# A decoder layer on eight cores: the first loads issued from one queue in order of need, three projections ahead of the key units, and new step orders

## The chip, the cores and the metric

The kernel runs on the eight cores of one Trainium2 chip, two sequences of the batch on each core; the cores exchange nothing. The metric is the device time in microseconds of the slowest core. Five engines work in parallel on each core: TensorE (PE, matrix multiplications and transposes), VectorE (DVE), ScalarE (ACT), GpSimd (POOL) and SyncE (SP), which in this program only issues DMAs. They meet at semaphores only.

## The reference

```python
x = x + attn(_layernorm(x), W_Q, W_K, W_V, W_O, b_Q, b_K, b_V, b_O)   # 16 heads, d 128, rotary, signed exp softmax
x = x + xattn(_layernorm(x), ctx, ...)  # fp8-rounded projections of ln(x); self attention over x (8 key groups),
                                        # and attention of the queries qx over ctx (1500 tokens), whose keys are
                                        # normalised: kx = _ln(ctx @ w_kv_x[:half].T)
x = x + ffn(_layernorm(x), ...)         # 16 experts, 4 of them chosen by a gate
...
kvx = jnp.einsum('bsi,oi->bso', cond, w_kv_x)
kx, vx = jnp.split(kvx, 2, axis=-1)
kx = _ln(kx.reshape(b, sc, g, d), kxln_w, kxln_b)
```

x is 16 x 56 x 256, the context 16 x 1500 x 256, all in float32.

## The kernel before, in words

One core has 112 rows (two sequences of 56) and two contexts of 1500 rows. The program has four phases: attention, cross (the fp8-rounded self attention and its queries), context (scores against the context, softmax, mixing with the context, projection) and experts. Per phase each engine has a list of instructions of its own. The order of these lists is written out as numbers: a step such as `project` of chunk c, `copy`, `rotate`, `turn` or `k_project` has a time (a number of chunks, or a lag behind a chunk's number), all steps of a phase are sorted by it (`in_order`), and every engine goes through the one sorted list and emits its part of each step. SyncE goes through a second sorted list of loads (`attention_loads`, `cross_loads`, `context_loads`). The numbers are no clock: only the order counts.

**Attention phase.** Twelve chunks (q, k, v of four quads of heads). For each, `project` (P in the text) is two float32 matmuls with the weights `w` (a ring of four buffers of 512 KB, L619) and one matmul that adds the bias (L623, from `b_r`, which lies in `q_lo`; two DVE instructions, L534 and L535, split it after it has landed). The product is in one of two PSUM banks; ACT's `copy` (L458) takes it out, so that chunk c + 2 can't be projected before chunk c is copied. POOL (L519, L520) and DVE (L563, L571) rotate it, PE turns it (`turn`, T, L629), ACT reads the turned block (L467).

Between these steps stand the **key units** (`k_project`, U, six matmuls at L207; 48 units in all, 24 of them in this phase). They only serve to get the sums of squares of the context's keys: product, square on ACT (L165), sum on DVE (L191), power on POOL. They need the key weights `wk` in two parts, hi and lo: DVE centres a quarter of them in place (`key_centre`, L541 to L543), ACT rounds it (`key_hi`, L451), DVE takes the rest (`key_lo`, L547). They also need the context's columns in two parts (`ctx_hi` on ACT, L158, `ctx_lo` on POOL, L172). The key weights are two loads of 512 KB into `spare` (`ctx_wk_dram`), the context's are loads of 250 KB into `stageT`. In the kernel before ACT issues both key weight loads and the first context load ahead of its first instruction, and SyncE everything else.

At the start PE does 6 short matmuls without use (`keep_busy`, L292; FILL[0]), turns the normalised x, does FILL[1] = 5 more of them, and then starts the projections.

**Context phase.** 14 chunks of 128 rows of queries: `score` (three parts, L1394), `soft` on DVE (L1333), `exp` and `scale` on ACT, `turn` (L1402, twelve transposes of the weights in three parts), `hi` (ACT, L1252) and `lo` (DVE, L1348), and for groups of chunks `mix` (four steps of 18 matmuls, L1416), `mixture` (ACT reads the mixed rows into `UT`, L1265), `out` (L1427) and `quantise` (DVE). At the end `project` c (PE, four matmuls, L1442 and L1443) multiplies with projection weights that come in 16 loads of 256 KB into six buffers; ACT (`p_hi`, L1277) and, in turns, POOL and DVE (`p_lo`, L1181) split each. A load c waits for `p_lo` c - 6, and SyncE issues loads in the one order of its list, the experts' weights (512 KB each) among them:

```python
                if step == "small":
                    sp.wait_ge(p_turned, 3 * NCHUNK)
...
                if c >= NPW:
                    done, n = p_lo_done[c % 2], (c - NPW) // 2 + 1
                    sp.wait_ge(done, n)
```

Projections 8 and on stand behind "small" in that list, so they wait until the last chunk's weights are turned.

## Time and profile before

| | |
|---|---|
| median of three runs | 395.89 us (395.23 to 398.84) |
| the profiled execution | 396.29 us, slowest core's span 394.5 us, so 1.8 us around it |
| spans of the eight cores | 387.3 to 394.5 us |
| mean granted TensorE clock | 0.972 (core 4) to 1.000 (core 2) of full |
| busy on the slowest core, core 4 | PE 371.8 us (94%), DVE 232.3 (59%), ACT 204.6 (52%), POOL 119.8 (30%) |
| the chain that ended last | PE 78%, DVE 8%, ACT 6%, DMA 5% |

A matmul's busy time reaches into its successor's, so that a row of key unit matmuls, each 0.4 us long, starts one every 0.23 us: a busy PE is one that always has something in it. What counts for the end is where PE has nothing, and where its clock is at the lower of its two levels.

### The profile page before, as it was taken

The numbers are of one execution on the slowest core, as the hardware profiler recorded it, in microseconds if no ns is written. First come the engines' busy times: TensorE is split into PE (matmuls) and PEld (weight loads), VectorE is DVE, ScalarE is ACT, GpSimd is POOL, SyncE is SP. The second block draws the span as 40 slices with busy tenths as digits, with TensorE's granted clock in tenths as the row PEclk, the third lists the DMA queues.
The fourth block names the chain that finished last, engine by engine and source line by source line (L and its number), as shares of the span: only waits on it lengthen the run. The fifth ranks groups of instructions, "written<-read, shape, count | busy, mean of one in ns | idle before, by whom it ended". The sixth has DMA issues, their size and how long they took to land.

```text
span 394.5 us, 6043 instructions; the slowest of 8 cores (387.3 to 394.5 us)
## 1 busy us (share of the span) xinstructions
PE 371.8 (94%) x2110; PEld 306.9 (78%) x2110; DVE 232.3 (59%) x597; ACT 204.6 (52%) x417; POOL 119.8 (30%) x111
## 2 busy tenths in 40 slices
PE   5799999998999999979899999999999997999996
PEld 5366776886766766667789999998999886989994
DVE  1976646653584767852654555428236572578885
ACT  1345665643767675852877477257455763131110
POOL 2333637666436544751103021012110143200000
PEclk9599999999999999998999999999999997899999
DMA  7955071830844320018497505035452359998000
GB/s 184 314 129 196 12 229 27 250 122 0 190 127 137 108 106 0 28 56 176 100 235 185 158 19 169 10 78 118 119 142 95 112 151 332 339 338 281 4 2 12
DMA packets 21149, 53.18 MB, mean 135 GB/s; under 512 B 2800, under 2 KB 7936, under 8 KB 20992
## 3 DMA queue, kind: packets, MB, share of 16 engines
q1 hardware_dynamic: 20304, 51.50, 44.8%
q10 hardware_dynamic: 816, 1.30, 1.4%
q8 instruction: 17, 0.28, 0.3%
q14 instruction: 12, 0.10, 0.1%
HBM read 52.58 MB, written 0.21 MB: 134 GB/s over the span
## 4 chain that ended last, share of the span: by engine, by line
PE 78%; DVE 8%; ACT 6%; DMA 5%; issue 2%; POOL 1%; SPq 1%; DVEq 0%; ACTq 0%
PE banks L207 16%; PE banks L1416 13%; PE banks L1394 10%; PE banks L1640 7%; PE banks L619 5%; PE banks L1402 4%; PE banks L957 4%; PE banks L1649 4%; DMA a_b_raw<-attn_b_dram 2%; PE banks L654 2%; DMA c_stage<-proj_w_dram 2%; ACT c_P L1239 2%; PE banks L1427 2%; DMA inv_dev<-deviation_rows 1%; ACT PT_hi L1252 1%
## 5 line engine op out<-in xcount | busy, mean ns | idle before, releaser
L1348 DVE TENSOR_TENSOR PT_lo<-banks,PT_hi 125x512 fp32r<-125x512 f32 x42 | 27.7, 686 | 38.1 <-ACT PT_hi L1252 37.9
L1416 PE MATMUL banks<-PT_hi,c_c_hi 125*128 125x256 f32 (+1 forms) x144 | 44.3, 308 | 0.1
L1252 ACT ACTIVATE PT_hi<-banks 125x512 fp32r<-125x512 f32 x42 | 23.8, 597 | 38.0 <-PE banks L1402 38.0
L1416 PE MATMUL banks<-PT_lo,c_c_hi 125*128 125x256 f32 (+1 forms) x144 | 43.3, 301 | 0.0
L1416 PE MATMUL banks<-PT_hi,c_c_lo 125*128 125x256 f32 (+1 forms) x144 | 43.3, 301 | 0.0
L191 DVE TENSOR_REDUCE kss<-sq 125x4 f32<-125x512 f32 x48 | 32.4, 681 | 13.3 <-ACT sq L165 13.0
L1309 POOL TENSOR_TENSOR c_c_lo<-sq,c_c_hi 125x768 fp32r<-125x768 f32 x8 | 14.7, 1844 | 77.8 <-ACT c_c_hi L1285 77.8
L165 ACT ACTIVATE sq<-banks 125x512 f32<-125x512 f32 x48 | 28.7, 599 | 18.5 <-PE banks L207 18.5
L183 POOL TENSOR_TENSOR krs<-kss,mhalf 125x16 f32<-125x16 f32 x12 | 35.4, 2952 | 1.0
L1394 PE MATMUL banks<-cT_hi,q_hi 128*128 128x500 f32 x84 | 34.8, 414 | 0.6 <-ACT rows L222 0.6
L1394 PE MATMUL banks<-cT_hi,q_lo 128*128 128x500 f32 x84 | 33.6, 400 | 0.0
L1394 PE MATMUL banks<-cT_lo,q_hi 128*128 128x500 f32 x84 | 33.3, 397 | 0.0
L1246 ACT ACTIVATE c_P<-c_P,c_rsum 128x500 f32<-128x500 f32 x42 | 28.4, 705 | 2.5 <-DVE c_rsum L1343 2.5
L1333 DVE CUSTOM_DVE_ANT_0 c_P<-banks,inv_dev 128x1500 f32<-128x1500 f32 x12 | 20.7, 1721 | 13.2 <-PE banks L1394 13.1
L1239 ACT ACTIVATE c_P<-c_P,c_ebias 128x1500 f32<-128x1500 f32 x14 | 21.7, 1551 | 12.6 <-DVE c_ebias L1339 12.6
L1402 PE MATMUL banks<-ident,c_P 128*125 128x128 f32 x168 | 24.1, 278 | 4.1 <-ACT c_P L1246 3.1
L1402 PEld LDWEIGHTS banks<-ident,c_P 128*125 128x125 f32 x168 | 21.9, 187 | 7.6 <-ACT c_P L1246 6.5
L1416 PEld LDWEIGHTS banks<-PT_lo,c_c_hi 125*128 125x128 f32 x144 | 27.3, 190 | 0.5
L1416 PEld LDWEIGHTS banks<-PT_hi,c_c_hi 125*128 125x128 f32 x144 | 27.3, 189 | 0.6 <-issue 0.2
L1416 PEld LDWEIGHTS banks<-PT_hi,c_c_lo 125*128 125x128 f32 x144 | 27.3, 189 | 0.0
L619 PE MATMUL banks<-w,a_xT 128*112 128x512 f32 x48 | 24.8, 642 | 2.0 <-DMA w<-w_dram 2.0
L1554 ACT ACTIVATE d_sg<-d_a 128x224 f32<-128x224 f32 x16 | 6.3, 392 | 33.5 <-DVE d_a L1573 33.5
(273 smaller groups left out, 885.2 us busy)
## 6 DMA issues: line engine op xcount, KB each, us to landing
w<-w_dram SPq DMA_DIRECT2D x24, 512.0 KB, 6.2
w_in_q<-w_dram SPq DMA_DIRECT2D x7, 512.0 KB, 8.6
d_w<-w_dram SPq DMA_DIRECT2D x14, 256.0 KB, 11.3
stageT<-ctxT_dram SPq DMA_DIRECT2D x14, 250.0 KB, 5.2
d_w<-w_dram SPq DMA_DIRECT2D x6, 512.0 KB, 12.6
sq<-ctx_dram SPq DMA_DIRECT2D x8, 375.0 KB
stageT<-proj_w_dram SPq DMA_DIRECT2D x9, 256.0 KB, 6.8
spare<-attn_wo_dram SPq DMA_DIRECT2D x4, 512.0 KB, 7.1
```

Of the source, the lines that this page charges most:

```text
L165: act.activation(k.sq[u % 4], k.p_keys[u % 2][0:TT_C], ACT.Square, scale=float(D) ** -0.5).then_inc(k.k_squared, 1)
L183: pool.tensor_tensor(out, sums, half, ALU.pow).then_inc(k.k_powed, 1)
L191: dve.tensor_reduce(out, k.sq[u % 4], AX_X, ALU.add).then_inc(k.k_summed, 1)
L207: ins = pe.matmul(k.p_keys[u % 2][0:TT_C].rearrange("p g e -> p (g e)"), x[:, kc, t0:t0 + TT_C], w[:, kc, half * CH:(half + 1) * CH], star ...
L619: pe.matmul(k.pj[n % 2], xT[:, kc, :], k.w[n % NW][:, kc, :], start=kc == 0, stop=False)
L1239: act.activation(P[i % 2][:], P[i % 2][:], ACT.Exp, scale=SCALE, bias=ebias[:, i % 2:i % 2 + 1], accum_out=esum[:, i % 4:i % 4 + 1]).then_ ...
L1246: act.mul(at, at, rsum[:, i % 4:i % 4 + 1]).then_inc(scaled, 1)
L1252: act.activation(k.PT_hi[0:TT_C, SLOT_OF[i], 4 * r:4 * r + 4, :], turned_at(i, r), ACT.Copy).then_inc(PT_hi_done, 1)
L1348: dve.tensor_tensor(k.PT_lo[0:TT_C, at[0], at[1], :], turned_at(i, r), k.PT_hi[0:TT_C, at[0], at[1], :].bitcast(F32), ALU.subtract).then_i ...
L1394: ins = pe.matmul(scores(i)[:, t, :], x[:, kc, b, m * QR:(m + 1) * QR], c[:, kc, :], start=n == 0, stop=n == len(terms) - 1)
L1402: ins = pe.transpose(turned_at(i, r)[:, a, :], P[i % 2][:, j * TT_C:(j + 1) * TT_C], k.ident[:])
L1416: ins = pe.matmul(mixed_at(n, kc), c[:, j, kc * 128:(kc + 1) * 128], p[0:TT_C, slots(n), j, :], start=j == 0 and t == 0, stop=j == NT_C - ...
```

## The change

All key weight loads and the first context load move from ACT's list to SyncE's (a new load step "keys"). SyncE's first loads are put into a new order, FILL[1] goes from 5 to 8 matmuls, and most of the numbers of the attention phase and some of the cross and context phases are new. No arithmetic is changed. After the change each line number from 442 on is lower by 1 to 3.

```diff
-FILL = (6, 5, 6, 20)
+FILL = (6, 8, 6, 20)
...
-A_UNIT_PARTS = ((14, 0.55, 12.18), (10, 12.44, 15.79))
+A_UNIT_PARTS = ((14, 2.05, 11.89), (10, 12.44, 15.89))
...
-A_FIRST_LOADS = {"x": -13.15, "biases": -7.48, "tables": -5.62, "vectors": 0.45, "out_bias": 0.64}
-A_FIRST_WEIGHTS = (-10.29, -4.52, -2.59, -0.28)
...
+A_FIRST_LOADS = {"x": -20, "biases": -18, "tables": -15, "vectors": -9, "out_bias": -8.5}
+A_FIRST_WEIGHTS = (-19, -17, -13.13, -10)
...
-                if step == "context" and n > 0:
+                if step == "keys":
+                    sp.dma_start(wk_half(wk_raw, n), wk_half(k.d_ctx_wk, n)).then_inc(wk_loaded[n], 16)
+                if step == "context":
                     keys.load(sp, n)
...
         def scalar(act):
-            act.dma_start(wk_half(wk_raw, 0), wk_half(k.d_ctx_wk, 0)).then_inc(wk_loaded[0], 16)
-            keys.load(act, 0)
-            act.dma_start(wk_half(wk_raw, 1), wk_half(k.d_ctx_wk, 1)).then_inc(wk_loaded[1], 16)
...
-C_MIX = (2.37, 2.31, 1.32, 1.41, 1.39, 2.09)
+C_MIX = (2.37, 2.31, 1.32, 1.41, 1.77, 1.92)
```

What the numbers do is best seen in the lists of the engines. SyncE at the start, before (L246 are projection weights, L151 context, L439 output weights; ACT's three loads stand in no row here):

```order
L422 DMA x<-x_dram 112x256
L246 DMA w0<-w_dram 128x1024
L426 DMA a_b_raw<-attn_b_dram 12x512 x2
L428 DMA tables<-tables_dram 112x480
L246 DMA w1<-w_dram 128x1024
L151 DMA stageT2<-ctxT_dram 128x2x250
L246 DMA w2<-w_dram 128x1024
L439 DMA spare0_51<-attn_wo_dram 128x1024
```

and after (L436 are the key weights):

```order
L422 DMA x<-x_dram 112x256
L246 DMA w0<-w_dram 128x1024
L426 DMA a_b_raw<-attn_b_dram 12x512 x2
L246 DMA w1<-w_dram 128x1024
L436 DMA spare1_52<-ctx_wk_dram 128x2x512
L428 DMA tables<-tables_dram 112x480
L151 DMA stageT0<-ctxT_dram 128x2x250
L246 DMA w2<-w_dram 128x1024
```

The second half of the key weights, the second context part and w3 follow behind these; the output weights come later.

TensorE at the start, before: the first projection, then the first key unit (six matmuls, the first four shown), and so on in turns:

```order
L292 MATMUL banks<-ident 128x128 x6
L604 MATMUL banks<-ident,a_xn 128x112 x2
L292 MATMUL banks<-ident 128x128 x5
L619 MATMUL banks<-w,a_xT 112x512 x2
L623 MATMUL banks<-q_lo,hot 112x512
L207 MATMUL banks<-wk_hi,cT_hi 125x512
L207 MATMUL banks<-wk_lo,cT_hi 125x512
L207 MATMUL banks<-wk_hi,cT_lo 125x512
```

and after:

```order
L292 MATMUL banks<-ident 128x128 x8
L618 MATMUL banks<-w,a_xT 112x512 x2
L622 MATMUL banks<-q_lo,hot 112x512
L618 MATMUL banks<-w,a_xT 112x512 x2
L622 MATMUL banks<-q_lo,hot 112x512
L618 MATMUL banks<-w,a_xT 112x512 x2
L622 MATMUL banks<-q_lo,hot 112x512
L628 MATMUL banks<-ident,tok 128x112 x4
L207 MATMUL banks<-wk_hi,cT_hi 125x512
```

So three projections and the first turn stand ahead of the first key unit. After them come P3 behind the second unit and T1 behind P3.

ScalarE at the end of the context phase, before (L1277 are `p_hi` 8 to 13 around the last `mixture`, L1265):

```order
L1277 ACTIVATE wk_hi<-stageT2 128x512
L1277 ACTIVATE PT_hi<-c_stage0 128x512
L1277 ACTIVATE PT_hi<-c_stage1 128x512
L1277 ACTIVATE PT_hi<-c_stage2 128x512
L1277 ACTIVATE PT_hi<-stageT0 128x512
L1265 ACTIVATE c_UT<-banks 128x256 x2
L1277 ACTIVATE PT_hi<-stageT1 128x512
```

and after:

```order
L1276 ACTIVATE wk_hi<-stageT2 128x512
L1276 ACTIVATE PT_hi<-c_stage0 128x512
L1276 ACTIVATE PT_hi<-c_stage1 128x512
L1276 ACTIVATE PT_hi<-c_stage2 128x512
L1264 ACTIVATE c_UT<-banks 128x256 x2
L1276 ACTIVATE PT_hi<-stageT0 128x512
```

The last `mixture` moves ahead of one `p_hi`. On PE, `mix` steps of group 4 move back: before, two of them (36 matmuls) stand between the turns of chunk 12 and those of chunk 13, behind two others that stood ahead; after, also two, but only one stands ahead. In the cross phase `stats` of chunk 0 on DVE moves behind the five instructions of `source_q` 2 (L104 to L108).

## Rows read from the trace of the kernel before

**Rows 1.** Spans and mean granted clock, two of the eight cores.

```profile
core 2: 387.3 us, clock 1.000
core 4: 394.5 us, clock 0.972
```

**Rows 2.** Windows on core 4: busy time of each engine, granted clock, DMA.

```profile
15.00:20.00 5.00, 4.18 (x8) 2.52 (x9) 4.86 (x9) 1.47 (x4) 2.24 (x3) 0.50 1.02 278
```

**Rows 3.** Timeline of core 4, start: start us, us, engine, line, what, [idle before].

```profile
5.47 2.05 PE L292 MATMUL banks<-ident 128*128 128x128 f32 x10
9.53 2.81 PE L619 MATMUL banks<-w,a_xT 128*112 128x512 f32 x4 [2.00 <-DMA w<-w_dram]
...
9.88 0.43 DVE L534 CAST q_lo<-a_b_raw 128x512 fp32r<-128x512 f32 x1 [4.96 <-DMA a_b_raw<-attn_b_dram]
...
11.06 0.69 DVE L541 TENSOR_REDUCE a_w_mean<-spare 128x4 f32<-128x512 f32 x1
...
12.71 0.63 ACT L451 ACTIVATE wk_hi<-spare 128x512 fp32r<-128x512 f32 x1 [6.63 <-DVE spare L543]
...
14.12 2.80 DVE L547 TENSOR_TENSOR wk_lo<-spare,wk_hi 128x512 fp32r<-128x512 f32 x2
...
15.49 0.87 POOL L519 TENSOR_TENSOR spare<-spare,tables 112x256 f32<-112x256 f32 x1 [0.28 <-ACT spare L458]
...
16.33 1.19 POOL L520 TENSOR_TENSOR spare<-spare,tables 112x256 f32<-112x256 f32 x1
```

**Rows 4.** DMA of core 4, 0 to 15 us: rate in 40 slices, one issue.

```profile
GB/s 0 0 0 0 60 227 123 218 339 213 33 0 131 120 208 235 284 325 271 252 285 285 293 296 282 276 346 348 366 286 345 394 340 399 359 356 296 334 365 341
...
stageT<-ctxT_dram ACTq DMA_DIRECT2D x1, 250.0 KB, 9.8
```

**Rows 5.** Chain that ended last on core 4: start us, us, what.

```profile
25.25 1.40 PE banks L207 x6
26.65 0.38 PE banks L629 x4
27.03 1.72 PE banks L619 x4
28.75 0.23 PE banks L623
```

**Rows 6.** The same on core 2, the fourth projection's last matmul.

```profile
26.54 0.23 PE banks L623
```

**Rows 7.** Timeline of core 4 around the last mixture.

```profile
330.35 0.63 ACT L1277 ACTIVATE PT_hi<-c_stage 128x512 fp32r<-128x512 f32 x1 [1.29 <-DMA c_stage<-proj_w_dram]
330.96 0.63 ACT L1277 ACTIVATE PT_hi<-stageT 128x512 fp32r<-128x512 f32 x1
331.50 0.64 ACT L1265 ACTIVATE c_UT<-banks 128x256 f32<-128x256 f32 x2
...
332.19 2.90 PE L1427 MATMUL banks<-c_UT,c_wv 128*128 128x112 f32 x12 [2.90 <-ACT c_UT L1265]
...
341.74 0.48 DVE L1379 SCALAR_TENSOR_TENSOR x<-banks,c_osc,x 112x256 f32<-112x256 f32 x1 [2.58 <-PE banks L1443]
```

**Rows 8.** Chain of core 4: the two mix steps ahead of the last turns.

```profile
309.73 4.32 PE banks L1416 x36
```

**Rows 9.** Windows on core 4 behind the last mixture.

```profile
332.00:334.00 2.00, 1.81 (x8) 1.81 (x9) 0.05 (x1) 0.77 (x2) 0.93 (x1) 0.50 0.93 271
```

**Rows 10.** Timeline of core 2, the same place as in rows 7.

```profile
327.78 1.59 PE L1427 MATMUL banks<-c_UT,c_wv 128*128 128x112 f32 x12 [2.27 <-ACT c_UT L1265]
...
334.59 0.48 DVE L1379 SCALAR_TENSOR_TENSOR x<-banks,c_osc,x 112x256 f32<-112x256 f32 x1 [1.10 <-PE banks L1443]
```

**Rows 11.** Timeline of core 4, DVE in the cross phase.

```profile
112.84 0.89 DVE L901 BATCH_NORM_STATS2 b_hstats<-banks 112x6 f32<-112x128 f32 x4 [0.67 <-PE banks L957]
...
114.33 0.21 DVE L104 TENSOR_SCALAR b_xy<-b_xy 128x224 bf16<-128x224 bf16 x1
...
115.39 0.39 DVE L108 TENSOR_TENSOR b_xq<-b_xw,b_xm 128x224 f32<-128x224 bf16 x1
```

More of the change, by code:

```diff
@@ L302 @@
 A_VALUES = 1.27
-A_CHUNK_LAGS = {"copy": 0.6, "rotate": 1.07, "rotated": 2.05, "turn": 1.62, "turn_read": 2.06}
-A_HEAD_LAGS = {"score": 2.69, "mask": 3.92, "sign": 3.67, "exp": 4.82, "sum": 5.43, "weigh": 5.74, "turn_w": 5.78, "turn_w_read": 6.51, "mix": 7.48, "mix_read": 8.81, "out": 10.17, "add": 11.26}
-A_UNIT_LAGS = {"k_project": 0.1, "k_square": 0.76, "k_sums": 1.77}
-A_UNIT_PARTS = ((14, 0.55, 12.18), (10, 12.44, 15.79))
-A_POWER_LAG = 4.41
-A_CONTEXT = {"key_centre": (-5.8, -5.78, -0.97, 0.37), "key_hi": (-1.67, -0.16, 1.05, 1.59), "key_lo": (-1.81, -1.71, 1.27, 2.86)}
+A_CHUNK_LAGS = {"copy": 0.68, "rotate": 1.44, "rotated": 2.05, "turn": 2.01, "turn_read": 2.06}
+A_HEAD_LAGS = {"score": 2.65, "mask": 3.92, "sign": 3.7, "exp": 4.9, "sum": 5.44, "weigh": 5.74, "turn_w": 5.78, "turn_w_read": 6.51, "mix": 7.48, "mix_read": 8.81, "out": 10.17, "add": 11.26}
+A_UNIT_LAGS = {"k_project": 0.11, "k_square": 0.76, "k_sums": 1.75}
+A_UNIT_PARTS = ((14, 2.05, 11.89), (10, 12.44, 15.89))
+A_POWER_LAG = 4.82
+A_CONTEXT = {"key_centre": (0.15, 0.83, 2.38, 2.6), "key_hi": (0.3, 0.8, 2.0, 3.0), "key_lo": (0.9, 0.94, 2.61, 3.2)}
 A_SCALES = 6.4
-A_PART_LAGS = {"ctx_hi": -1.92, "ctx_lo": 0.16}
+A_PART_LAGS = {"ctx_hi": -2.39, "ctx_lo": 0.16}
 A_TURN_KEYS = {"keys_turn": 4.97, "keys_turn_read": 4.84}
-A_FIRST_LOADS = {"x": -13.15, "biases": -7.48, "tables": -5.62, "vectors": 0.45, "out_bias": 0.64}
-A_FIRST_WEIGHTS = (-10.29, -4.52, -2.59, -0.28)
-A_KEY_LOADS = (-6.79, -4.78)
-A_WEIGHT_LEAD = 3.04
-A_OUT_LOADS = (-1.66, 7.1, 8.4, 14.53)
-A_PART_LOADS = (-5.06, -1.64, -2.82, -0.62, 1.46, 5.06, 8.32, 10.5, 14.48)
+A_FIRST_LOADS = {"x": -20, "biases": -18, "tables": -15, "vectors": -9, "out_bias": -8.5}
+A_FIRST_WEIGHTS = (-19, -17, -13.13, -10)
+A_KEY_LOADS = (-16, -12)
+A_WEIGHT_LEAD = 3.83
+A_OUT_LOADS = (0.2, 7.1, 8.43, 14.53)
+A_PART_LOADS = (-14, -11, -8, 1.56, 2.75, 5.25, 8.32, 10.5, 14.48)
 def spread(*parts):
@@ L670 @@
 X_SOURCE_LAGS = {"source": -7.26, "source_q": -2.6, "source_s": -0.76}
-X_CHUNK_LAGS = {"stats": 0.19, "power": 0.6, "apply": 1.51, "turn": 1.93, "turn_read": 2.34}
+X_CHUNK_LAGS = {"stats": 0.54, "power": 0.6, "apply": 1.51, "turn": 1.93, "turn_read": 2.34}
 X_HEAD_LAGS = {"score": 2.17, "greatest": 2.58, "exp": 2.92, "sum": 3.16, "weigh": 3.44, "turn_w": 3.19, "turn_w_read": 3.86, "mix": 4.71, "smooth": 4.84, "quantise": 6.73}
@@ L1051 @@
 C_AGAIN_LAGS = {"again_hi": 0.0, "again_lo": 0.05}
-C_SPLIT = ((4, 13.42, 14.76), (10, 14.7, 17.27), (2, 17.7, 19.23))
-C_SPLIT_LAGS = {"p_hi": 0.0, "p_lo": -0.06}
+C_SPLIT = ((4, 13.42, 14.9), (10, 14.7, 17.27), (2, 17.7, 19.23))
+C_SPLIT_LAGS = {"p_hi": -0.04, "p_lo": -0.06}
 C_PROJECT = ((5, 16.14, 17.69), (11, 19.6, 20.78))
```

14 lines of the change are left out of this document (7 added, 7 removed).

## Prediction, made before the changed kernel was run

> **What bounds the kernel now.** I read the spans of the cores first, then the windows, then the waits, the chain that ended last and the timelines of the places where PE stood still. Core 4 is the slowest with 394.5 us, core 2 the fastest with 387.3 us, and only core 2 has the full clock all through [rows 1]. PE is the bound: between the start and the cross phase it always has work, so that other engines' orders matter only where PE runs out of it. Two places stand out.
>
> The first is the start. PE ends its fill at 5.47 + 2.05 = 7.52 us and waits 2.00 us for the first weights; the biases, which its third matmul needs, land only at 9.86, DVE having waited 4.96 us for them [rows 3]. Then its work for the first key unit is not ready: DVE is still centring and splitting the key weights. Behind these holes the granted clock is 0.50 from 15 to 20 us, the level of 1.2 GHz [rows 2]. At 28.98 us core 4 has done four projections, three units and two turns [rows 5]; core 2, which kept 2.4 GHz, has done the same at 26.77 [rows 6]. This work is 4 x 1.95 + 3 x 1.40 + 2 x 0.38 = 12.8 us long at the full clock [rows 5].
>
> The second is the last `out`. PE waits 2.90 us for `UT` on core 4 [rows 7] and 2.27 us on core 2 [rows 10]. ACT reads `UT` only behind two `p_hi`, the first of which waited for a load until 330.33 [rows 7]. Then the clock is at 0.50 [rows 9]. From this `out` to the end of the projections core 4 takes 341.74 - 332.19 = 9.5 us [rows 7], core 2 334.59 - 327.78 = 6.8 us [rows 10]: 2.7 us for the clock.
>
> **The start, worked out.** Before, two queues share the engines; after, one. The bytes ahead of each load on the new list, at core 4's own rates [rows 4] summed slice by slice (0.375 us each): x and w0 (624 KB) are in at 5.7 us, the biases at 5.9, w1 (1184 KB) at 7.4, the first key weights (1696 KB) at 9.6, the first context part (2156 KB) at 11.0, w2 (2668 KB) at 12.5; w3 (3942 KB) comes at about 16.2 by the last slices' rate. Before, the first context part was issued at 1.41 us and took 9.8 [rows 4]: 11.2, which I take after too.
>
> PE: three more fill matmuls at 0.41 us each (2.05 for five) [rows 3] end the fill at 8.75. By then w0, the biases and their 1.1 us on DVE are done, so the fill covers them all and costs nothing unless w0 comes before 7.5. P0 to 10.7, P1 to 12.65 (1.95 each). P2 needs its bank, so ACT's copy of chunk 0, and on ACT's list this stands behind the context part (11.2 to 11.8) and the first `key_hi` (to 12.4, 0.63 each [rows 3]): copied at 13.0, P2 to 14.95. T0 needs the rotation. POOL takes 0.87 + 1.19 us [rows 3] plus gaps, to 15.1. DVE has `key_centre` 0 from 9.6 (two passes of 0.69 and a short one, 1.56 us) and 1 to 12.7, then two `key_lo`, 2.80 us together where POOL works beside them [rows 3] and 1.4 where it doesn't; the second waits for ACT at 13.6. So 15.0, and two passes of the rotation more: T0 at 16.4. The units 0 and 1 run 16.8 to 19.6 (POOL's `ctx_lo`, moved behind the rotation, is done at 16.4 too), P3 to 21.55. T1 needs DVE: `key_centre` 2 and 3, one `key_lo` and two passes from 16.4 on are 5.2 us, 21.6. The third unit waits for the last `key_lo`, 22.3, and ends at 23.6. That is the same work as at 28.98 before: **-5.4 us** on core 4, -3.2 on core 2. DVE now sets this stretch, no longer the loads. If the two `key_lo` run at 0.69 it is 1.4 less, -6.8; if the context part lands 2 us later, -3.4.
>
> The later weights have slack: w3 is needed at 19.6. ACT loses three issues that stood ahead of everything and gains nothing by that, since it waits for x anyway. SyncE has three issues more in its row; each took 0.6 us on ACT, and the transfers behind it take longer than that, 1.5 us for 512 KB at some 340 GB/s [rows 4].
>
> Here a rule of the Trainium skill bears on the change ("DMA: Bandwidth & Descriptors", section "Queues, rings and completion order"): each DMA engine takes turns between the queues that have work for it, and inside one queue a later transfer may finish before an earlier one. The first half is what rows 4 fit: w0 landed 3.8 us later than its bytes alone would have. The second half would make my order of landing too strict; by it the first context part could come as late as everything queued near it, and that is the rival of the loads below.
>
> **The other phases.** In the cross phase DVE starts `stats` 0 as soon as the projection is there, after 0.67 us of idle [rows 11]. Now the five instructions of a quantisation stand ahead, 114.33 to 115.78, so 1.45 us; they can begin in that idle time, which leaves about 0.7 us of delay, and the first turn waits behind it: **+0.7 us**, between 0 and 1.45. Other steps there and in the context phase's beginning change places with neighbours on other engines; nothing of 0.6 us and more moves ahead of something PE waits for, so 0, with 0.5 either way.
>
> At the end of the context phase one mix step of 18 matmuls, half of 4.32 us [rows 8], moves from ahead of the last turns to behind them. So these are done 2.16 us earlier, and so is the start of the loads that wait for them, the one that landed at 330.33 among them: 328.2. ACT's `p_hi` is done at 328.8, `UT` with its 0.64 at 329.5, because it no longer stands behind the second `p_hi`. PE had come there at 332.19 - 2.90 = 329.3. **-2.7 us**. The mix steps moved are the same work elsewhere, and cost nothing as long as their `PT_lo` is there; they cover turns that waited. If the loads come no earlier, only the second `p_hi` is saved, -0.6. With no hole worth the name the clock should stay up: **-2.7 us**, and 0 if the hole stays.
>
> Sum: 394.5 - 5.4 + 0.7 - 2.7 - 2.7 = 384.4 us span on core 4. The profiled execution has 1.8 us around the span and is 0.4 above the median: 385.8, rounded to **386 us**. Core 2 would come to 387.3 - 3.2 + 0.7 - 2.3 = 382.5, so core 4 or one like it stays the slowest.
>
> **Rivals.** (a) The loads don't come in the order of their issue: one queue's transfers run beside one another and the context part and the key weights land some 3 us late; at the end the loads that free `UT` are held by the experts' weights as before. The start then gives 2.0, the end 0.6, the clock nothing: 394.5 - 2.0 + 0.7 - 0.6 + 1.4 = 394.0. For it speaks that the end's loads compete with 512 KB transfers; against it that with the present order x landed first and that the fill covers w0 up to 8.75. (b) Half of it: the start as forecast, the end saved only in part, the clock down again: 394.5 - 5.4 + 0.7 - 1.2 + 1.4 = 390. (c) Slower: PE has holes at 12.65 and 14.95 us, and the clock goes to 0.50 there as it did before [rows 2], while DVE's chain keeps PE ragged. If some 10 us of PE work run at 1.2 GHz they take 10 us more, the same work is done at 33.6 instead of 28.98, and with +0.7 and -0.6 that is 399.2 + 1.4 = 400.6. It decides from about 9 us of such work on; 5 us of it would only use up the gain. Against it: core 2's holes before were of the same size, and it kept 1.000 [rows 1]. The skill's page "TensorE: Matmul & The Clock Gate" (Part 1) says that busy stretches raise the clock and idle ones lower it, and by that rule the hole at 14.95 is a risk. The trace agrees in that both low stretches stand behind a hole [rows 2, 3, 7, 9].
>
> **How the numbers follow.** 1% of 395.9 is 4 us, about what a measurement of this kernel tells from no change. The forecast, 381.5 to 389, has 0.62; (b) 0.18; (a) 0.12; (c) 0.04; a larger gain, below 381.5, 0.04. The range from 381 to 393 leaves out (a), (c) and little else. Faster by over 1% (below 391.9) 0.82, within 1% 0.14, slower 0.04.
>
> **What would show it.** In the changed kernel's profile the first projection starts at 8.75 us without a wait for `w`; DVE no longer waits for the biases beyond 7 us; the third unit ends near 23.6 us; the granted clock of 15 to 20 us is near 1; the wait of the last `out` for `UT` is below 1 us; there is 0.7 us more idle at the first turn of the cross phase. I am wrong if the context part lands after 13 us, if copies on ACT hold P2 much beyond 13, if PE shows new waits between 25 and 100 us, where it had none of weight, or if the slowest core's clock at 330 to 340 us is still at 0.5.

## The result, and the profile after

| | before | after |
|---|---|---|
| median of 14 runs each, in turns on the same chip | 397.68 us | 393.01 us |
| ratio, with its 95% interval | | 0.9879 [0.9851, 0.9907] |
| the profiled execution; its slowest span | 396.29; 394.5 (core 4) | 391.4; 389.6 (core 5) |

The change makes the kernel 1.2% faster, 4.7 us, where 386 us was forecast (some 10 us less than the 395.9 of the runs shown before, with a range of 381.5 to 389). In these runs the kernel before took 397.7 us, so 1.8 of the 7.0 us between 386 and 393.0 lie in the level of the runs, and the rest is a gain about half as large as forecast. The medians are over all 14 runs, while every ratio, here and below, leaves out the runs in which the cores of one die had a lower granted clock than the others and the time was some per cent longer.

Spans and granted clocks of after, three of the eight cores, answering to [rows 1]:

```profile
core 3: 388.0 us, clock 0.990
...
core 5: 389.6 us, clock 0.989
core 6: 389.2 us, clock 0.985
```

In this execution the cores lie within 1.6 us of each other, where before they lay 7.2 us apart. Over all the runs that count, the spread is 3.4 us in the median after and 5.8 to 7.5 before: the slow cores gained most.

I split the time by events that every core has: the start of the last weight matmul of the attention phase's projections, the end of the first `soft` step of the context phase, and the addition to x behind that phase's last projection. Before on core 4 and after on core 5, each the slowest of its run:

| | before, core 4 | after, core 5 | difference |
|---|---|---|---|
| last projection of the attention phase | 65.4 | 64.0 | -1.4 |
| from there to the end of the first `soft` step | 119.0 | 119.3 | +0.3 |
| from there to the addition to x | 157.3 | 153.6 | -3.7 |
| the rest | | | -0.1 |

On the other seven cores of after the third stretch is 152.0 to 152.1 us, against 153.6 to 157.3 before. The median of the last projection moved by 0.6 us only, from 64.9 to 64.4. One profile of each is thin for this, since other kernels below share these two starts: it is 64.9, 66.6 and 66.5 with the old start (before, e3, e8) and 64.4, 65.1, 64.6 and 65.4 with the new one (after, e4, e7, e17), 1.1 us less in the mean. So the end of the context phase gave about what was forecast, and the start did not.

The timeline of the start, core 5 after, answers to [rows 3] (start, length, engine, line, operation, idle before it and what ended it):

```profile
5.65 2.04 PE L292 MATMUL banks<-ident 128*128 128x128 f32 x16
...
7.03 0.43 DVE L533 CAST q_lo<-a_b_raw 128x512 fp32r<-128x512 f32 x1 [1.92 <-DMA a_b_raw<-attn_b_dram]
...
7.52 1.88 PE L618 MATMUL banks<-w,a_xT 128*112 128x512 f32 x4
...
11.46 0.69 DVE L540 TENSOR_REDUCE a_w_mean<-spare 128x4 f32<-128x512 f32 x1 [3.29 <-DMA spare<-ctx_wk_dram]
...
13.88 0.62 ACT L158 ACTIVATE cT_hi<-stageT 128x500 fp32r<-128x500 f32 x1 [7.63 <-DMA stageT<-ctxT_dram]
...
14.92 0.58 ACT L457 ACTIVATE spare<-banks 112x512 f32<-112x512 f32 x1
...
16.20 3.57 PE L618 MATMUL banks<-w,a_xT 128*112 128x512 f32 x4 [4.62 <-DMA w<-w_dram]
...
17.55 1.64 DVE L562 TENSOR_TENSOR tok<-spare,tables 112x512 f32<-112x512 f32 x1
...
19.22 1.11 DVE L570 TENSOR_TENSOR tok<-tok,spare 112x512 f32<-112x512 f32 x1
...
20.39 0.60 PE L628 MATMUL banks<-ident,tok 112*128 112x112 f32 x4 [0.38 <-DVE tok L570]
```

The biases and the first two projections are no longer waited for. But TensorE then stands still for 4.6 us, and the third projection, with 3.57 us for four passes that take 1.88 above, runs at a lower clock. The window says so (busy per engine, clock, DMA share, GB/s):

```profile
15.00:20.00 5.00, 3.79 (x5) 1.38 (x5) 4.61 (x4) 1.50 (x4) 4.35 (x5) 0.66 0.98 281
```

The chain that ended last, of core 5 (start, length, what), begins with one transfer:

```profile
4.36 9.50 DMA stageT<-ctxT_dram
13.86 0.02 issue
13.88 0.62 ACT cT_hi L158
14.50 0.52 ACT wk_hi L450
15.02 0.49 ACT spare L457
```

The context part is issued at about 4.4 us and lands at 13.86: 9.5 us for 250 KB. The DMA view of the same core, 0 to 20 us, in 40 slices of 0.5 us, answers to [rows 4]:

```profile
GB/s 0 0 0 57 238 254 401 356 25 33 66 102 238 348 332 188 188 172 131 123 198 138 266 287 224 293 339 422 369 380 324 186 204 314 281 365 332 261 242 303
```

Summed up, this core had moved 2.21 MB (2156 KB of 1024 bytes, all up to the context part) at 12.6 us and 2.73 MB (2668 KB, all up to the third weights) at 14.1 us. If each load landed as soon as the bytes up to its own had been moved, these would be the landings of the context part and of the third weights. They landed at 13.9 and 16.2.

The trace has more on this: it notes each increment of a load's semaphore, and a load of this size lands in sixteen of them. On core 5 the sixteen of the context part came between 12.58 and 13.86 us. Of the third weights fifteen came between 13.82 and 14.98, and the last at 16.16. So the order of issue was kept, here and in the first nine of the weight, key, table and context loads on all eight cores of after. What is late is the last sixteenth of a load: 1.8 us behind the first for the context part and 2.0 for the third weights (medians of the eight cores).

The end, core 5, answers to [rows 7]: `mixture` and `out`, and then the last projection:

```profile
326.19 0.63 ACT L1276 ACTIVATE PT_hi<-c_stage 128x512 fp32r<-128x512 f32 x1 [2.10 <-DMA c_stage<-proj_w_dram]
...
326.90 0.66 ACT L1264 ACTIVATE c_UT<-banks 128x256 f32<-128x256 f32 x2
...
328.13 1.49 PE L1426 MATMUL banks<-c_UT,c_wv 128*128 128x112 f32 x12
...
336.13 0.38 PE L1441 MATMUL banks<-cT_hi,xout 128*112 128x256 f32 x1 [1.33 <-DVE cT_lo L1180]
336.92 0.48 DVE L1378 SCALAR_TENSOR_TENSOR x<-banks,c_osc,x 112x256 f32<-112x256 f32 x1 [0.83 <-PE banks L1442]
```

`UT` is read behind one `p_hi` and is there before TensorE wants it. From `out` to the addition it is 336.92 - 328.13 = 8.8 us at the full clock, where core 4 had 9.5 at the lower one and core 2 had 6.8; 1.3 us of it is a new wait of the last projection for its `p_lo`, whose load was in flight from 325.50 to 334.63 us. No other core of this execution has that wait.

### The profile page after: what moved, and what is told of

Same layout as the page of the kernel before. It is cut to its first block, busy times and chain, and to the rows that moved or that the text cites. A ratio compares the mean times of both kernels' runs of the same rounds, so it can differ in the third digit from the quotient of the medians.

```text
span 389.6 us, 6055 instructions; the slowest of 8 cores (388.0 to 389.6 us)
## 1 busy us (share of the span) xinstructions
PE 366.6 (94%) x2116; PEld 303.1 (78%) x2116; DVE 232.1 (60%) x597; ACT 204.2 (52%) x417; POOL 120.9 (31%) x111
## 4 chain that ended last, share of the span: by engine, by line
PE 68%; DMA 7%; ACT 7%; DVE 6%; issue 6%; POOL 4%; SPq 1%; DVEq 0%; POOLq 0%; ACTq 0%
PE banks L1415 13%; PE banks L207 12%; PE banks L1393 11%; PE banks L1639 7%; PE banks L1401 5%; PE banks L1648 4%; DMA c_stage<-proj_w_dram 4%; PE banks L956 4%; DMA stageT<-ctxT_dram 2%; PE banks L618 2%; PE banks L653 2%; ACT c_P L1238 2%; DMA inv_dev<-deviation_rows 1%; POOL spare L518 1%; PE banks L647 1%
## 5 line engine op out<-in xcount | busy, mean ns | idle before, releaser
L191 DVE TENSOR_REDUCE kss<-sq 125x4 f32<-125x512 f32 x48 | 32.4, 681 | 15.0 <-ACT sq L165 14.7
L1308 POOL TENSOR_TENSOR c_c_lo<-sq,c_c_hi 125x768 fp32r<-125x768 f32 x8 | 14.7, 1842 | 77.8 <-ACT c_c_hi L1284 77.8
L165 ACT ACTIVATE sq<-banks 125x512 f32<-125x512 f32 x48 | 28.8, 600 | 15.7 <-PE banks L207 15.5
L183 POOL TENSOR_TENSOR krs<-kss,mhalf 125x16 f32<-125x16 f32 x12 | 35.8, 2980 | 1.0
L618 PE MATMUL banks<-w,a_xT 128*112 128x512 f32 x48 | 24.2, 630 | 4.6 <-DMA w<-w_dram 4.6
L1332 DVE CUSTOM_DVE_ANT_0 c_P<-banks,inv_dev 128x1500 f32<-128x1500 f32 x12 | 20.7, 1721 | 13.0 <-PE banks L1393 13.0
## 6 DMA issues: line engine op xcount, KB each, us to landing
d_w<-w_dram SPq DMA_DIRECT2D x6, 512.0 KB, 14.1
```

Source lines behind the costliest of these rows:

```text
L165: act.activation(k.sq[u % 4], k.p_keys[u % 2][0:TT_C], ACT.Square, scale=float(D) ** -0.5).then_inc(k.k_squared, 1)
L183: pool.tensor_tensor(out, sums, half, ALU.pow).then_inc(k.k_powed, 1)
L191: dve.tensor_reduce(out, k.sq[u % 4], AX_X, ALU.add).then_inc(k.k_summed, 1)
L618: pe.matmul(k.pj[n % 2], xT[:, kc, :], k.w[n % NW][:, kc, :], start=kc == 0, stop=False)
```

## The experiments

Seventeen runs: sixteen kernels, and the changed one once more; all ratios are against the kernel before, run beside them, with 95% intervals. The table has the start of what each column names, median of the eight cores, us; VectorE's first pass on the biases or on the key weights (a landing where the pass waits for nothing else), and the splitting of the context part on ScalarE (near its landing in after, e1, e9, e13, e14 and e17; in before, e2, e5, e10, e15 and e16 it stands behind other work). P2, T0, U0 and P3 are the third projection, first turn, first unit and fourth projection on TensorE.

| kernel | biases | key weights | context part | P2 | T0 | U0 | P3 | ratio |
|---|---|---|---|---|---|---|---|---|
| before | 9.5 | 10.7 | 12.9 | 22.6 | 22.2 | 13.6 | 26.4 | 1 |
| after | 7.0 | 11.8 | 14.1 | 16.0 | 20.6 | 20.9 | 24.0 | 0.9879 |
| e1 ScalarE's queue back | 10.7 | 11.8 | 11.7 | 17.3 | 20.3 | 20.7 | 23.6 | 0.9873 |
| e2 before, one queue | 12.0 | 13.2 | 15.4 | 25.2 | 24.8 | 16.1 | 28.9 | 1.0028 |
| e5 weights first | 7.6 | 15.0 | 17.2 | 12.3 | 14.2 | 17.9 | 24.2 | 0.9884 |
| e6 copies first | 7.0 | 14.1 | 16.8 | 16.1 | 21.6 | 22.2 | 26.3 | 0.9911 |
| e9 hold | 7.1 | 11.8 | 13.3 | 15.0 | 20.5 | 20.9 | 24.8 | 0.9903 |
| e10 hold, weights first | 7.5 | 14.0 | 16.2 | 12.3 | 14.3 | 17.0 | 23.8 | 0.9908 |
| e11 steps only | 10.5 | 11.7 | 11.5 | 17.9 | 20.6 | 20.9 | 24.8 | 1.0073 |
| e12 two queues, weights first | 10.8 | 18.4 | 20.6 | 17.4 | 19.4 | 21.4 | 27.5 | 0.9936 |
| e13 no centring | 7.5 | 12.1 | 14.3 | 16.3 | 20.8 | 21.4 | 24.7 | 0.9891 |
| e14 hold, no centring | 7.1 | 11.7 | 12.9 | 14.7 | 19.4 | 19.8 | 24.2 | 0.9883 |
| e15 two copies | 7.2 | 11.5 | 14.4 | 15.1 | 20.2 | 20.6 | 24.4 | 0.9880 |
| e16 hold, two copies | 6.9 | 12.0 | 14.2 | 15.3 | 20.4 | 21.0 | 24.8 | 0.9869 |
| e17 after again | 7.1 | 12.3 | 14.8 | 16.6 | 21.3 | 21.8 | 25.0 | 0.9897 |

P3 can be compared between kernels with after's step order only: before has one unit and one turn more ahead of it, some 1.8 us.

**e1 and e2: the number of queues.** e1 adds these lines to ScalarE's list of after and takes the loads from SyncE; e2 takes them away from before, and SyncE issues the three loads in turns with its own:

```diff
+            act.dma_start(wk_half(wk_raw, 0), wk_half(k.d_ctx_wk, 0)).then_inc(wk_loaded[0], 16)
+            keys.load(act, 0)
+            act.dma_start(wk_half(wk_raw, 1), wk_half(k.d_ctx_wk, 1)).then_inc(wk_loaded[1], 16)
```

> The changed kernel, with the two key weight loads and the first context load issued by ScalarE's queue again, as in the kernel before; all orders of steps stay new. Theory Q (one queue moves the first loads at a lower rate than two: w2 landed at about 16 us and some 3.4 MB came in the first 16 us, where two queues brought about 3.8 MB): with two queues the rate of the first 16 us is about 3.8 MB again, w2 lands at 14 us or before, the holes of PE ahead of the third projection shrink from 4 to 2 us, and the time falls by 1 to 2 us against the changed kernel (ratio to before 0.983 to 0.986). Theory O (the rate is the same on average and the landing depends on what stands ahead): w2's bytes are the same sum, so it lands at 16 us as now and the ratio stays 0.988. A third: the first weights come later than the end of the fill, as in the kernel before (9.5 us), PE has a hole of 2 us there, the clock falls, and the ratio is 0.990 or above.

> The kernel before, with its three ScalarE loads moved to SyncE's list (key weights right behind x, context part behind w0, second key weights behind the biases), nothing else. Theory Q: less than 3.5 MB in the first 16 us, the third projection's weights and the context part land 1 to 3 us later than before, and the time rises by 1 to 2 us (ratio 1.003 to 1.006). Theory O: bytes in the first 16 us as before (3.7 to 3.9 MB) and a ratio of 0.998 to 1.002.

e1: 393.29 us, ratio 0.9873 [0.9846, 0.9901]. e2: 399.35 us, 1.0028 [1.0012, 1.0045]. In the first 16 us the median core moved 3.77 MB before and 3.39 in e2, 3.47 after and 3.58 in e1. Over all kernels without a wait on the loads it is 3.52 to 3.77 MB with two queues (before, e1, e3, e8, e11, e12) and 3.32 to 3.55 with one (after, e2, e4 to e7, e13, e15, e17): one queue moves less, and with the order of before that costs 1.1 us, as forecast for a lower rate. Whether the rate itself is lower or the three loads are only issued later, the runs don't separate. With the order of after it is paid for: with two queues the context part comes 2.4 us earlier, but the small biases 3.7 us later and the third weights 1.3, with the same time. The forecast for e1, third weights at 14 us and a gain of 1 to 2, missed.

**e3, e4 and e8: which phase.** e3 is before with the context phase's numbers of after, e4 is after with those of before, e8 is before with one edit:

```diff
-C_MIX = (2.37, 2.31, 1.32, 1.41, 1.39, 2.09)
+C_MIX = (2.37, 2.31, 1.32, 1.41, 1.77, 1.92)
```

> The kernel before with the context phase's numbers of the changed kernel alone. By the starts of the phases' last score in both traces (2.2 us less from the first softmax to the last score, PE's 18 matmuls moved behind it, and the lost hole of 0 to 3 us at the last out), I expect 1 to 3.5 us less: ratio 0.991 to 0.997, and the wait of the last out for UT below 0.5 us. If the forecast's mechanism is void (only the same work elsewhere), 0.999 to 1.001.

> The changed kernel with the context phase's numbers of the kernel before: loads, attention and cross orders new. If the gain of the change is mostly that of the context phase, the ratio is 0.995 to 1.000; if the start brings what was forecast, 0.985. The medians of the cores' twelfth projection (65.0 before, 64.3 after) say 0.7 us less at the end of attention and nothing more at the end of cross: 0.997 to 1.000. The hole at the last out (2 to 3 us) should be back.

> The kernel before with nothing but the last two times of the mix steps changed (one step of 18 matmuls behind the last turns, the last mixture ahead of two p_hi). Theory (this one edit is what shortens the context phase, all its other numbers are worth nothing): the time from the first soft step to the last score falls by 2 us as with all context numbers, ratio 0.990 to 0.993, as with all of them (0.9915). Rival (the other numbers, the score and scale order and the split at the end, carry part of it): ratio 0.994 to 0.998.

e3: 394.72 us, 0.9915 [0.9898, 0.9932]; e4: 397.87 us, 0.9972 [0.9952, 0.9992]; e8: 394.80 us, 0.9924 [0.9906, 0.9942]. The context phase carries 0.85 of the 1.2%, all else 0.28, and the two add up. The one edit of e8 is 0.76 of it; it moves the mix step, and with it the last `mixture` goes ahead of two `p_hi`, which isn't taken apart further. All three ratios lie in the ranges expected. From the end of the first `soft` step to the last score all eight cores of e8 took 121.5 us, as after (121.4 to 121.5), and 123.6 to 123.7 before; to the addition 152.0 to 152.4. `mixture` and `out` on core 4 of e8, at the place of [rows 7]:

```profile
329.43 0.66 ACT L1265 ACTIVATE c_UT<-banks 128x256 f32<-128x256 f32 x2
...
330.65 1.49 PE L1427 MATMUL banks<-c_UT,c_wv 128*128 128x112 f32 x12
```

**e7: the cross phase.** After with the cross numbers of before.

> The changed kernel with the cross phase's numbers of the kernel before. The forecast priced the new ones at +0.7 us (the statistics of chunk 0 behind a quantisation). If that holds, the time from the first to the last projection of the phase is some 0.5 us shorter than with the new numbers, and the ratio to before 0.986 to 0.987 instead of 0.988. Rival (the new numbers pay this back later in the phase or in the next one): the same time or slower, ratio 0.988 to 0.990.

Ratio 0.9889 [0.9862, 0.9917]: not told apart from after by time. By the traces it is 51.1 us from the first to the last projection of the phase with the old numbers (before and e7) and 51.7 with the new (after), 0.6 us more. The wait that was forecast is there, core 5 of after:

```profile
116.46 0.60 PE L966 MATMUL banks<-ident,tok 112*128 112x112 f32 x4 [0.76 <-ACT tok L824]
```

But the phase also begins earlier with the new numbers: from the last addition of the attention phase to the first projection of this one it is 15.5 to 15.6 us in after and 16.1 in e7 and before, on every core. So from the attention phase's last projection to the start of the first `soft` step after and e7 take the same 117.7 us (on the cores that have the clock loss near 177 us told of below; 116.2 on the others). The new numbers cost nothing in sum, and the rival was right.

**e5, e6, e11: the order at the start.**

```diff
-A_FIRST_WEIGHTS = (-19, -17, -13.13, -10)
+A_FIRST_WEIGHTS = (-19, -17, -16.5, -10)      # e5; tables at -16.8
```

On ScalarE e5 has the copies of chunks 0 and 1 ahead of the context part, and on VectorE the rotation of chunk 0 ahead of the centring of the key weights. e6 has the copies and the first pass of that rotation moved so, with the loads of after. e11 is after with the loads of before, two queues included.

> The changed kernel, with the third weights ahead of the key weights and the context part in the load order, the tables ahead of them too, and on ScalarE the copies of chunks 0 and 1 ahead of the context part and the first key_hi (the rotation of chunk 0 on VectorE ahead of the first key_centre). Theory (the start still waits for bytes that come in an order that leaves TensorE idle: the third projection waits 4.6 us): the hole in front of P2 falls below 1.5 us, T0 starts near 14 instead of 20.4, the first unit near 17.5, the third unit ends 2 to 3.5 us earlier, and so does the last projection of the phase; ratio to before about 0.980 to 0.983 instead of 0.988. Rival (the key units' chain of key weights, centring and splitting sets the start whatever the order of the weights): U0 as late as before or 1 to 2 us later, third unit within 1 us of the changed kernel's, ratio 0.986 to 0.990.

> The changed kernel with its load order, only ScalarE's copies of chunks 0 and 1 ahead of the context part and the first key_hi, and the first pass of rotation 0 ahead of key_centre 0 on VectorE. Theory (the third weights' landing at about 16 us binds, not the engines' order): P2 starts as late as in the changed kernel, the first turn right behind it, so 0.4 to 1 us earlier only; ratio 0.985 to 0.989. Rival (the order on ScalarE, where two copies stand behind a wait for the context part, is what made the turn late): T0 and U0 2 us and more earlier, ratio below 0.985.

> The changed kernel with the first loads of the kernel before (the order on SyncE, and ScalarE issuing the key weights and the first context part). The two queues move more (3.77 MB in the first 16 us instead of 3.47), but the third weights stand seventh on SyncE. Theory (the order of loads is what the new steps need, and it costs more than the second queue brings): P2 starts near 16 and the fourth projection no earlier than in the changed kernel; ratio 0.987 to 0.991. Rival (the steps alone bring the gain and the one queue costs 1 us of it, as it did when the kernel before was given one queue): ratio 0.984 to 0.986.

e5 (0.9884 [0.9863, 0.9905]) took the hole at P2 away: P2 at 12.3 and T0 at 14.2 instead of 16.0 and 20.6. The key weights then land at 15.0 instead of 11.8, the units wait for them, and P3 is no earlier, 24.2. The waits of TensorE up to 30 us, core 5 (total, times, longest):

```profile
PE banks L207 <- ACT cT_hi L158: 3.8, 1, 3.8
PE banks L292 <- POOL ident L499: 2.1, 1, 2.1
PE banks L207 <- DVE wk_lo L547: 1.1, 1, 1.1
```

The hole of 4.6 us became two of 3.8 and 1.1. The rival was right in the ratio; the first unit came 3 us earlier than in after, but P3 gained nothing. e6 (0.9911 [0.9886, 0.9936]) doesn't separate what it was to: the pass of the rotation that I had put ahead of the centring waits for the tables (13.69 us on core 3), and delayed it by 2.3 us. e11 (1.0073 [1.0049, 1.0098]) is slower than before, by another way than either theory: SyncE stands 11.0 us (8.4 before) at a context load whose buffer the new steps free later, with the weights behind it. On core 3, SyncE's issue, and then TensorE's wait between 27 and 100 us:

```profile
8.22 11.01 SPq L151 DMA_DIRECT2D stageT<-ctxT_dram  x2
```

```profile
PE banks L619 <- DMA w<-w_dram: 6.1, 2, 4.1
```

So the new steps of all phases with the old loads are slower than the kernel before: they need the new load order. The new load order with the old steps wasn't run.

**e9, e10, e12: earlier landings.** e9 adds this to after, and e10 adds it to e5; e12 is e5 with ScalarE's queue:

```diff
                 if step == "keys":
+                    if n == 1:
+                        sp.wait_ge(wk_loaded[0], 16)
```

> The changed kernel, with one wait more on SyncE: the second half of the key weights and all loads behind it (second context part, fourth weights and so on, 0.76 MB and more) are issued only when the first half of the key weights has landed. Theory (one queue's transfers run beside one another: in the changed kernel's core 5, 2.67 MB had been moved at 13.9 us, yet the third weights, for which 2.67 MB had to be moved in order of issue, landed at 16.2): with less behind them the context part lands 1 to 1.5 us earlier (median of the cores near 12.9 instead of 14.0) and the third weights near 14 instead of 16.0, and the first unit starts some 2 us earlier; the fourth weights land at about 18 to 19, still ahead of P3. Ratio to before near 0.983 to 0.986. Rival (a transfer takes its time whatever stands behind it, or the rate falls with fewer in flight): context part and third weights land as late as before, and what is held lands later; ratio 0.988 to 0.993.

> The kernel with the third weights ahead of the key weights (e5_weights_first), with the same wait on SyncE. There the third weights were in time, and the units' chain from the landing of the key weights (14.8 us) set the rest of the start. Theory: the key weights land 1 to 2 us earlier, the fourth projection starts near 22.5 instead of 24.3, ratio 0.981 to 0.985. Rival: no landing is earlier, ratio 0.987 to 0.991.

> The kernel with the third weights ahead of the key weights (e5_weights_first), with the key weights and the first context part issued by ScalarE again. One queue moved 3.36 MB in the first 16 us there, and the key weights landed at 14.8 us. Theory (the start is set by landings, and two queues move more, 3.77 MB in the kernel before): key weights in by 10 to 11 us, the third weights by 13, the first unit near 15.5, the fourth projection near 22; ratio to before 0.978 to 0.983. Rival (as with e1_act_loads, what one list gains by an earlier landing the other loses): the third weights near 15, P3 at 23 to 24, ratio 0.985 to 0.990.

The changed kernel itself differs by 0.7 us between its two profiles, so one pair shows nothing. But seven profiles have the loads of after (after, e4, e6, e7, e13, e15, e17) and three have them with the hold (e9, e14, e16). The context part landed at 13.3 to 14.7 us without the hold and at 12.9 to 13.9 with it, the third weights at 14.8 to 16.2 and at 14.2 to 15.2 (medians of the eight cores). The means are 0.9 and 1.1 us apart. The last sixteenth of the third weights came 1.9 to 2.3 us behind the first without the hold and 1.1 to 1.6 with it. So what stands behind a load in its queue holds up its last parts, by some 1 us here. P3 didn't gain by it (24.8 and 23.8, after 24.0 and 25.0), nor did the time: 0.9903 [0.9879, 0.9927] and 0.9908 [0.9874, 0.9941]. The rivals were right in the ratio, though their landings were not. In e9 TensorE waited elsewhere, core 5:

```profile
PE banks L630 <- DVE tok L572: 3.1, 1, 3.1
PE banks L620 <- ACT spare L459: 2.5, 1, 2.5
```

The one is the first turn, the other P2, for ScalarE's copy. On core 0 of after, too, P2 waited 4.4 us for the copy and not for the weights. e12 (0.9936 [0.9904, 0.9969]) has the flaw of e6: the rotation stands ahead of the centring, and with two queues its tables (16.0 us on core 3) and the copy of chunk 0 are so late that it holds the centring up to 18.4. It missed the range of either theory.

**e13 to e17: the chain on the other engines.** e13 (on after) and e14 (on e9) leave out the centring of the key weights, a part of the computation. e15 (on after) and e16 (on e9) put ScalarE's copies 0 and 1 ahead of the context part. e17 is the changed kernel again.

```diff
-                    link(dve.tensor_reduce(mean, heads, AX_X, ALU.add))      # e13, e14
...
+                    dve.tensor_scalar(mean, heads[:, :, 0], 1.0 / D, None, ALU.mult).then_inc(wk_centred, 1)
+A_MOVED = {("copy", 0): 0.05, ("copy", 1): 0.06, ("ctx_hi", 0): 0.07}      # e15, e16
```

> The changed kernel without the centring of the key weights on VectorE (the sum, the scaling and the subtraction of four quarters, 1.56 us each; one short pass of 0.17 us stands for them). This leaves out a part of the computation. Theory (two limits stand side by side at the start: the landings, with the third weights at 16 us, and VectorE's chain from the key weights to the first turn): taking the chain alone away moves the first unit by 0.4 to 1.5 us only, since P2 stays at 16, and the fourth projection by 1 us; ratio 0.984 to 0.988. Rival (VectorE's chain alone sets the start): the first unit 2.5 us earlier and more, ratio 0.979 to 0.983.

> The kernel with the hold on SyncE (e9_hold: context part and third weights landed some 1 us earlier, the first unit did not start earlier, the first turn waiting up to 3.1 us for VectorE) without the centring on VectorE, as above. Theory (in e9_hold the chain had become the limit): the first unit comes 2 us and more earlier than in e9_hold, earlier than in either edit alone; ratio 0.980 to 0.986. Rival (the spread between cores and the late fourth weights hold the rest of the start all the same): the fourth projection no earlier than in e9_hold, ratio 0.988 to 0.991.

> The changed kernel with ScalarE's copies of chunks 0 and 1 ahead of the context part on its list, and nothing else moved (e6_copies_first had also put a pass of the rotation, which waits for the tables, ahead of the centring). Theory (the context part's landing at 14.1 us is followed by a chain of 6.5 us, key_hi, copy 0, POOL's and VectorE's rotation, to the first turn at 20.6; in four of the kernels so far it was as long): without the copy behind the context part, P2 starts at the third weights' landing, still near 16, the first turn near 18.3 and the first unit near 18.5, the fourth projection 1.5 to 2.5 us earlier (24.0 in the changed kernel); ratio to before 0.981 to 0.985. Rival (VectorE's passes for the key weights hold the first unit anyway): fourth projection within 0.7 us of 24.0, ratio 0.986 to 0.990.

> The same with the wait on SyncE (e9_hold), which brought context part and third weights in about 1 us earlier, while P2 then waited for ScalarE's copy. Theory: P2 near 14.5, the first turn near 17, the fourth projection near 21.5 to 22.5; ratio 0.978 to 0.984, the fastest so far. Rival: as the run before or slower, since the late loads (second half of the key weights, fourth weights) come later; ratio 0.986 to 0.991.

> The changed kernel itself once more, on the same chip as the two beside it. Expected: 0.9879 as before, within 0.002; if it falls outside, differences of 0.2% between kernels of different calls say nothing.

e13: 0.9891 [0.9865, 0.9916], with nothing earlier than in after, so both theories fell. VectorE's centring isn't in the chain that sets the first turn in this order of steps: T0 stands 6.5 us behind the context part, 6.5 us in after too. e14: 0.9883 [0.9857, 0.9910], the rival's ratio; T0 is at 19.4, again 6.5 us behind the context part. What follows that landing, on core 3 of e14:

```profile
13.70 0.62 ACT L158 ACTIVATE cT_hi<-stageT 128x500 fp32r<-128x500 f32 x1 [6.56 <-DMA stageT<-ctxT_dram]
...
14.75 0.58 ACT L459 ACTIVATE spare<-banks 112x512 f32<-112x512 f32 x1
...
15.87 1.58 DVE L545 TENSOR_TENSOR wk_lo<-spare,wk_hi 128x512 fp32r<-128x512 f32 x1 [0.31 <-ACT wk_hi L452]
...
16.86 1.61 POOL L172 TENSOR_TENSOR cT_lo<-stageT,cT_hi 128x500 fp32r<-128x500 f32 x1
17.38 1.64 DVE L561 TENSOR_TENSOR tok<-spare,tables 112x512 f32<-112x512 f32 x1
...
19.05 1.11 DVE L569 TENSOR_TENSOR tok<-tok,spare 112x512 f32<-112x512 f32 x1
...
20.21 0.61 PE L627 MATMUL banks<-ident,tok 112*128 112x112 f32 x4 [2.57 <-DVE tok L569]
```

The copy waits for the context part, POOL for the copy, and then three VectorE passes take 1.58, 1.64 and 1.11 us while POOL works beside them; the same pass as the first, at 14.87 with POOL idle, took 0.69.

e15 (0.9880 [0.9860, 0.9900]) and e16 (0.9869 [0.9848, 0.9890]) take the copy out of this chain. Against e17 beside them (0.9897 [0.9870, 0.9923]) P2 starts 1.5 and 1.3 us earlier, P3 0.6 and 0.2. The theory, 1.5 to 2.5 us at P3, fell, and both ratios are the rivals': POOL then rotates while VectorE centres. On core 7 of e15:

```profile
14.80 1.80 DVE L542 TENSOR_SCALAR a_w_mean<-a_w_mean 128x4 f32<-128x4 f32 x1
...
15.85 3.55 PE L619 MATMUL banks<-w,a_xT 128*112 128x512 f32 x4 [2.15 <-DMA w<-w_dram]
...
16.64 1.18 DVE L543 TENSOR_TENSOR spare<-spare,a_w_mean 128x512 f32<-128x512 f32 x1
...
20.20 0.69 DVE L571 TENSOR_TENSOR tok<-tok,spare 112x512 f32<-112x512 f32 x1
```

A pass over 4 numbers per row, 0.17 us long elsewhere, took 1.80, and P2 still ran at the lower clock behind its hole. Why P3 gained less than P2 is read from this one core and not isolated. e17 came out 0.0018 above the first result, inside what was expected of a repeat, so differences of 0.2% between kernels say nothing. e16 has the lowest ratio of all, but its interval overlaps that of e17 and of after; whether it beats the changed kernel is open.

## Why the prediction was wrong, step by step

**The bound and the two places** were right: from 30 to 66 us TensorE was busy 36.0 of 36 us before and 35.8 after, so only its start and the last `out` could give anything.

**The start is the step that failed.** It was the term of -5.4 us, and it was -1.4 on the slowest core, -0.6 in the median of these two profiles and -1.1 over the seven profiles named above. By its own steps:
- The fill was to end at 8.75 with 0.41 us a matmul. The eight took 2.04 us and ended at 7.5. The five of before had been spaced 0.43 us up to 6.99 us and 0.22 after that, the two levels of the clock; in after all but the first were spaced 0.22. It cost nothing, as said, because w0 was there.
- Landings: the first key weights were to be in at 9.6, the context part at 11.0 to 11.2, the third weights at 12.5. They came at 11.5, 13.9 and 16.2 on core 5, and medians of 11.8, 14.1 and at latest 16.0. Two errors lie in this. I took the rate of two queues for one: on core 5 the bytes up to the third weights were moved at 14.1, 1.6 us late. And I let each load land when the bytes up to its own had been moved: 2.1 us more, 1.2 of them for the last of its sixteen parts. For the context part it is 1.4 and 1.3 us. The first error is shown by the kernels with one queue and with two; of the second the holds take away some 1 us, and what makes the last part late is open.
- P2 was forecast for 13.0, behind the copy and the context part. That was the right chain, with 14.1 to start from, and at the same time the third weights were late; either gives 16. Behind this hole P2 ran at the lower clock, 3.57 us for 1.88, 1.7 us that the forecast had as a risk in rival (c) and not in the sum.
- T0 was forecast 5.2 us behind the context part, and came 6.5 behind it, since the sum had slow passes on VectorE for the two `key_lo` and not for the rotation too. From T0 to the end of the third unit the forecast had 7.2 us, and core 5 shows 7.0. So the miss of 4 us at T0 (16.4 against 20.4 on core 5) is 2.7 us of landing and 1.3 of chain, and it is carried on unchanged. The two limits stand side by side: P2 ended only at 20.0, so T0 could have come at most 0.4 us earlier without earlier third weights.

**The cross phase**, +0.7: the wait of 0.8 us is where it was forecast, but the phase began 0.6 us earlier, and its new numbers cost nothing in sum (e7). That the stretch came to +0.3, not far from +0.7, is luck: from the last projection to the last addition of the attention phase it takes 29.8 us instead of 29.4, also in e4 and e7, so this belongs to the new attention steps, and it was in no term.

**The end**, -2.7 and -2.7 for the clock: right in mechanism and, for core 4, in size. The turns came 2.2 us earlier (forecast 2.16), no last `out` waits for `UT` on any core, the granted clock of core 5 is 1.00 from 330 to 340 us where [rows 9] had 0.50. The stretch that was 157.3 us on core 4 is 152.0 on seven cores, -5.3 for a forecast of -5.4. Core 5 shows 153.6, because of the wait for `p_lo`, and it was the slowest; that wait was in no term. Cores that had lost less before gained less: 153.6 to 152.0 at the other end.

Together: of the 5.2 us between the forecast span of 384.4 and the measured 389.6, the start is 4.0, the end 1.7, the phases between -0.4 and the rest -0.1.

**Rivals.** The change of -4.7 us lies between (b), -5.9, and (a), -1.9, and is nearer to (b); but (b) kept the start and halved the end, and it was the other way round. Of (a) half came true: the context part landed 3 us and the key weights 2 us late, which it priced at -2.0 for the start. Its reason came true in part only: the loads landed in the order of their issue, but each overlapped with those behind it. With that and the end as forecast the sum is 394.5 - 2.0 + 0.7 - 5.4 = 387.8 of span; 389.6 was measured. (c) did not come: one projection at the lower clock costs 1.7 us and not 10. The statement that I am wrong if the context part lands after 13 us was the one that decided.

The page "DMA: Bandwidth & Descriptors" of the Trainium skill (section "Queues, rings and completion order") says that inside one queue a later transfer may finish before an earlier one. Among the loads looked at here none did. But a load overlaps with those behind it: the second half of the key weights, issued behind the third weights, had its first sixteenth in at 15.13 us on core 5, ahead of the third weights' last at 16.16. Context part and third weights landed when 0.4 and 0.6 MB more than the bytes up to them had been moved.

## What to carry to other kernels

When many loads are issued at once, don't cost a load by the bytes ahead of it alone: it has landed when its last part has, here 1.3 to 2.1 us later on core 5, and the rate is to be taken from a stretch with the same number of queues. At this start another order of loads moved the hole and didn't remove it: four other orders and queue splits (e1, e5, e9, e10) put the fourth projection between 23.6 and 24.8 us, where the changed kernel has 24.0 and, run again, 25.0. That bytes alone are the limit isn't shown by this. Before a term is priced by a wait that an edit adds, the time between two events around it is to be compared, since the wait can be paid back ahead of it, as in the cross phase. A wait whose end lies on one engine's list is found by asking what a list holds behind one late landing, and the cheapest edit here was one step of ready work moved behind a turn that others waited for.

## What the runs showed of the hardware that I had not expected

- One queue moved less than two in the first 16 us: 3.32 to 3.55 against 3.52 to 3.77 MB, and 3.39 against 3.77 with the same loads in nearly the same order (e2, before), though the share of busy DMA engines was 0.96 at 161 GB/s (core 5 of after, 7.5 to 10 us) and 0.99 at 292 (core 4 of before, the same window).
- A load lands in sixteen parts, and the last can be far behind: on core 5 of after fifteen parts of the first weights were in at 4.44 us and the sixteenth at 6.62, and of the third weights at 14.98 and 16.16.
- A VectorE pass beside a working POOL took up to 1.64 us instead of 0.69, and a tiny one 1.80 instead of 0.17. Not every pass is held: the sum of the next quarter, a TENSOR_REDUCE, took 0.67 at 20.25 us on core 5 of after with POOL busy up to 20.94. In e15 POOL's work came earlier and other passes were the slow ones.
- Near 177 us, at the start of the context phase, the granted clock falls to 0.5 for a while on six cores of before, four of after and seven of e17. These cores take 1.5 us longer up to the first `soft` step (117.3 against 115.8 us from the attention phase's last projection before, 117.7 against 116.2 after).
- Loads of the same size in the same queue took from 5.4 to 15.0 us from issue to landing (the projection weights, 512 KB each, up to 30 us on core 5 of after).
